# Softmax denominators of most heads inverted as 8 elements per partition, and spread back through DRAM

### Which function is being tuned?

```python
x = x + L0(gn(x)); x = x + L1(gn(x))          # x: (2, 256, 32, 32) float32
# both layers: 8 heads of 32 channels over t = 1024 positions
q, k, v = split(W_qkv @ gn(x) + b)
attn = softmax(q^T k / sqrt(32), axis=-1)      # 1024 x 1024 per head and image
out  = W_p @ (attn @ v) + b_p
```

### What does the change do?

For 26 of the 32 heads ("far": all but the last head of each iteration and heads 5 and 6 of the last iteration) the two reciprocals of 128x128 are replaced. ScalarE copies the denominators out of PSUM at (4, 0), a transfer lays the 1024 distinct values of four partitions out as 128x8, VectorE inverts those at (6, 0), a second transfer writes them to DRAM, and a third reads them back, each quarter repeated over 32 partitions. The product, the high part and the low part move to (1, 0), (1, 1) and (2, 0) of the head after, and the regrouping moves one head later with them. The other heads keep their order.

```diff
@@ -108,6 +108,9 @@
 FIRST_TRANSPOSE_AT = 5
 DEN_AT, TRANSPOSE_AT, EVAC_MAX_AT, INVERT_AT, NORMALIZE_AT = 3, 2, (2, 1), [(4, 0), (5, 0)], (5, 1)
 HIGH_OUT_AT, LOW_OUT_AT = (6, 0), (6, 1)
+DEN_COPY_AT, INVERT_COLUMNS_AT = (4, 0), (6, 0)
+FAR_NORMALIZE_AT, FAR_HIGH_OUT_AT, FAR_LOW_OUT_AT = (1, 0), (1, 1), (2, 0)
+DEN_COLS = 1024 // 128
 WARM_UP = 9
 LAST_ORDER = [0, 2, 1, 3]
@@ -132,6 +135,17 @@
         return [(2, k)]
     step = UNITS * h + k
     return [(p // UNITS - h, p % UNITS) for p in range(pieces_sent(step), pieces_sent(step + 1))]
+
+
+def far(i, h):
+
+    return h != HEADS - 1 and not (i == ITERS - 1 and h >= HEADS - 3)
+
+
+def head_back(i, h, back):
+
+    n = HEADS * i + h - back
+    return (n // HEADS, n % HEADS) if n >= 0 else None
 def at_step(table, part, where):
@@ -175,6 +189,11 @@
         psums = sb("psums", [P, 2, T])
         rden = sb("rden", [P, TQ])
+
+        den_rows = sb("den_rows", [P, TQ])
+        den_cols = sb("den_cols", [P, DEN_COLS])
+        inverse_cols = sb("inverse_cols", [P, DEN_COLS])
+        inverse = nc.dram_tensor("inverse_denominators", (T,), F32, kind="Internal").ap()
         head_out = sb("head_out", [P, 2, 2, TQ], F32R)
         attn = sb("attn", [P, 2, CT, T], F32R)
         max_part = sb("max_part", [P, 2, UNITS])
...
@@ -252,6 +276,13 @@
             if value > 0:
                 eng.wait_ge(s, value)
+
+        def fars_before(i, h):
+
+            return sum(far(a, b) for a in range(ITERS) for b in range(HEADS) if HEADS * a + b < HEADS * i + h)
+
+        def nears_before(i, h):
+            return HEADS * i + h - fars_before(i, h)
         def head_rows(h):
             return (h // SLOTS, slice(D * (h % SLOTS), D * (h % SLOTS) + D))
@@ -392,6 +423,28 @@
                 wait_all((av_mm, CHUNKS * (HEADS * i + HEADS - 1) + 4 * (j + 1)), (v_evac, 4 * (i + 1) + 4))
                 sp.dma_start(v_now[:, 4 * j:4 * j + 4, :], v_next[:, 4 * j:4 * j + 4, :]).then_inc(v_in[j], 16)
+            def denominators_to_columns(i, h):
+
+                n = fars_before(i, h)
+                sp.wait_ge(den_copied, n + 1)
+                wait(sp, cols_done, n)
+                sp.dma_start(den_cols[:, :], den_rows[0:P:D, :].rearrange("j (p e) -> j p e", e=DEN_COLS)).then_inc(den_in, 16)
+
+            def inverse_to_rows(i, h):
+
+                n = fars_before(i, h)
+                sp.wait_ge(cols_done, n + 1)
+                wait(sp, rden_in, 16 * n)
+                sp.dma_start(inverse.rearrange("(p e) -> p e", e=DEN_COLS), inverse_cols[:, :]).then_inc(inverse_out, 16)
+
+            def inverse_back(i, h):
+
+                n = fars_before(i, h)
+                sp.wait_ge(inverse_out, 16 * (n + 1))
+                wait(sp, product_done, HEADS * i + h)
+                sp.dma_start(rden[:, :], inverse.rearrange("(j o t) -> j o t", j=QUARTERS, o=1).broadcast_to((QUARTERS, D, TQ))
+                             ).then_inc(rden_in, 16)
+
             def store(img, k):
                 sp.dma_start(out_view[img, :, k // 2, HALF * (k % 2):HALF * (k % 2) + HALF],
@@ -410,15 +463,17 @@
                         shift(i + 1, 0)
                     if h == HEADS - 1 and not last:
                         take_values(i, 0)
-                    if h == 0:
-                        if not first:
-                            regroup(i - 1, HEADS - 1)
-                    elif h == 2:
-
-                        regroup(i, 0)
-                        regroup(i, 1)
-                    elif h > 2:
-                        regroup(i, h - 1)
+                    done = head_back(i, h, 2)
+                    if done and far(*done):
+                        regroup(*done)
+                    done = head_back(i, h, 1)
+                    if done and far(*done):
+                        denominators_to_columns(*done)
+                        inverse_to_rows(*done)
+                    elif done:
+                        regroup(*done)
+                    if done and far(*done):
+                        inverse_back(*done)
                     if last and h == 3:
                         for k in range(4):
@@ -564,6 +619,13 @@
                 act.wait_ge(product_done, HEADS * i + h + 1)
                 wait(act, attn_in[h % 2], 64 * (4 * i + h // 2))
                 nc.scalar.copy(head_out[:, h % 2, 0, :], acc[h % 2][:, 0:TQ]).then_inc(head_high, 1)
+
+            def copy_denominators(i, h):
+
+                n = fars_before(i, h)
+                act.wait_ge(den_mm, HEADS * i + h + 1)
+                wait(act, den_in, 16 * n)
+                nc.scalar.copy(den_rows[:, :], acc[h % 2][:, TQ:2 * TQ]).then_inc(den_copied, 1)
             def first_keys():
@@ -610,8 +672,14 @@
                                     for a in range(2):
                                         if steps[a] == (h, c, u):
                                             normalize(i + 1, half, (i + 1) % IMAGES, a)
-                            if (c, u) == HIGH_OUT_AT and (h > 0 or not first):
-                                head_out_high(*((i, h - 1) if h > 0 else (i - 1, HEADS - 1)))
+                            done = head_back(i, h, 2)
+                            if (c, u) == FAR_HIGH_OUT_AT and done and far(*done):
+                                head_out_high(*done)
+                            done = head_back(i, h, 1)
+                            if (c, u) == DEN_COPY_AT and done and far(*done):
+                                copy_denominators(*done)
+                            if (c, u) == HIGH_OUT_AT and done and not far(*done):
+                                head_out_high(*done)
                             if (c, u) == ((FIRST_TRANSPOSE_AT, 1) if first and h == 0 else EVAC_MAX_AT):
                                 if h + 1 < HEADS:
                                     evac_max(i, h + 1)
@@ -673,10 +741,19 @@
                 where = misc if n == HEADS * ITERS - 1 else acc[h % 2]
                 nc.vector.reciprocal(rden[:, cols], where[:, TQ:2 * TQ][:, cols]).then_inc(rden_done, 1)
+            def invert_columns(i, h):
+                n = fars_before(i, h)
+                dve.wait_ge(den_in, 16 * (n + 1))
+                wait(dve, inverse_out, 16 * n)
+                nc.vector.reciprocal(inverse_cols[:, :], den_cols[:, :]).then_inc(cols_done, 1)
+
             def product(i, h):
                 n = HEADS * i + h
-                dve.wait_ge(rden_done, 2 * (n + 1))
+                if far(i, h):
+                    dve.wait_ge(rden_in, 16 * (fars_before(i, h) + 1))
+                else:
+                    dve.wait_ge(rden_done, 2 * (nears_before(i, h) + 1))
                 if n == HEADS * ITERS - 1:
                     dve.wait_ge(av_mm, CHUNKS * HEADS * ITERS)
                 nc.vector.tensor_tensor(acc[h % 2][:, 0:TQ], acc[h % 2][:, 0:TQ], rden[:, :],
@@ -802,8 +879,17 @@
                                     norm_second(i + 1)
                                 if here == VAR_AT:
                                     norm_var(i + 1)
-                            if h > 0 or not first:
-                                done = (i, h - 1) if h > 0 else (i - 1, HEADS - 1)
+                            done = head_back(i, h, 2)
+                            if done and far(*done):
+                                if (c, u) == FAR_NORMALIZE_AT:
+                                    product(*done)
+                                if (c, u) == FAR_LOW_OUT_AT:
+                                    head_out_low(*done)
+                            done = head_back(i, h, 1)
+                            if done and far(*done):
+                                if (c, u) == INVERT_COLUMNS_AT:
+                                    invert_columns(*done)
+                            elif done:
                                 if (c, u) in INVERT_AT:
                                     invert_half(*done, INVERT_AT.index((c, u)))
                                 if (c, u) == NORMALIZE_AT:
```

More of the change, by code:

```diff
@@ L244, in attention_blocks @@
         rden_done = sem("rden_done")
+        den_copied = sem("den_copied")
+        den_in = sem("den_in")
+        cols_done = sem("cols_done")
+        inverse_out = sem("inverse_out")
+        rden_in = sem("rden_in")
         head_done = sem("head_done")
```

### Where does the old version spend its time?

The page is one execution under the profiler, slowest core; times in us unless marked ns, Lnnn a source line. Parts: engine busy times, 40 slices in busy tenths (PEclk is TensorE's granted clock), DMA queues, the critical chain, the costliest instruction groups (busy, mean ns, idle before and its releaser), DMA issues.

```text
span 587.9 us, 11215 instructions
## 1 busy us (share of the span) xinstructions
PE 551.4 (94%) x4146; PEld 339.5 (58%) x4146; DVE 450.0 (77%) x787; ACT 344.8 (59%) x666; POOL 490.8 (83%) x238
## 2 busy tenths in 40 slices
PE   3889899999999999999999999899999999999996
PEld 3766444566765565466666566456666556555554
DVE  3587898778778898669778888788778788887534
ACT  3514556756666545756666645776666555665681
POOL 3414788989999998979999999889899999989891
PEclk9998999999999999999999999999999999999999
DMA  7441221223333421333313333331224432333002
GB/s 295 84 96 36 56 55 46 59 62 73 72 73 99 88 66 40 72 73 73 69 42 86 95 73 73 73 73 37 55 57 109 109 72 55 87 100 68 20 20 90
DMA packets 23302, 43.74 MB, mean 74 GB/s; under 512 B 5840, under 2 KB 14288, under 8 KB 23248
## 3 DMA queue, kind: packets, MB, share of 16 engines
q1 hardware_dynamic: 23152, 42.76, 29.4%
q10 hardware_dynamic: 96, 0.26, 0.2%
HBM read 4.33 MB, written 2.10 MB: 11 GB/s over the span
## 4 chain that ended last, share of the span: by engine, by line
PE 73%; DVE 15%; ACT 4%; issue 3%; POOL 2%; DMA 2%; POOLq 0%; SPq 0%; DVEq 0%; ACTq 0%
PE score_q L909 20%; PE acc L935 18%; PE score_t L892 16%; PE misc L963 11%; DVE max_part L654 7%; DVE rden L674 4%; PE acc L952 4%; POOL psums L502 2%; ACT probs L602 2%; DVE qk L761 1%; PE acc L963 1%; DMA probs<-in_w 1%; PE score_t L963 1%; ACT xn_hi L556 1%; DVE acc L682 1%
## 5 line engine op out<-in xcount | busy, mean ns | idle before, releaser
L654 DVE TENSOR_REDUCE max_part<-score_q 128x1 f32<-128x512 f32 x512 | 329.1, 677 | 101.0 <-PE score_q L909 100.2
L502 POOL TENSOR_TENSOR psums<-psums,probs 128x1024 f32<-128x1024 f32 x160 | 381.5, 2385 | 21.7 <-ACT probs L602 0.7
L602 ACT ACTIVATE probs<-score_t 128x512 f32<-128x512 f32 x496 | 280.0, 598 | 198.9 <-PE score_t L892 193.7
L909 PE MATMUL score_q<-k_stack,q_stack 96*128 96x512 f32 x512 | 219.7, 434 | 11.6 <-DVE max_part L654 9.5
L892 PE MATMUL score_t<-q_stack,k_stack 97*128 97x512 f32 x496 | 202.7, 411 | 5.0 <-ACT probs L602 4.9
L909 PEld LDWEIGHTS score_q<-k_stack,q_stack 96*128 96x128 f32 x512 | 96.8, 190 | 88.9 <-issue 36.2
L935 PE MATMUL acc<-probs,v_now 128*32 128x256 f32 x2048 | 138.1, 387 | 0.0
L892 PEld LDWEIGHTS score_t<-q_stack,k_stack 97*128 97x128 f32 x496 | 94.1, 191 | 39.8 <-ACT probs L602 25.8
L502 POOL TENSOR_TENSOR psums<-probs 128x1024 f32<-128x1024 f32 x32 | 76.4, 2386 | 40.8 <-ACT probs L602 38.1
L935 PEld LDWEIGHTS acc<-probs,v_now 128*32 128x32 f32 x2048 | 53.8, 109 | 64.1 <-issue 37.4
L674 DVE RECIPROCAL rden<-acc 128x128 f32<-128x128 f32 x62 | 58.5, 946 | 11.6 <-PE acc L952 11.6
(11 more groups left out here) (130 smaller groups left out, 381.5 us busy)
## 6 DMA issues: line engine op xcount, KB each, us to landing
q_stack<-qk_hi SPq DMA_DIRECT2D x64, 128.0 KB, 2.3
k_stack<-qk_hi SPq DMA_DIRECT2D x62, 128.0 KB, 2.4
attn<-head_out SPq DMA_DIRECT2D x124, 64.0 KB, 2.0
q_stack<-qk SPq DMA_DIRECT2D x32, 128.0 KB, 2.4
k_stack<-qk SPq DMA_DIRECT2D x32, 128.0 KB, 2.4
v_now<-v_next SPq DMA_DIRECT2D x6, 512.0 KB, 3.1
xs<-in_x SPq DMA_DIRECT2D x4, 512.0 KB, 6.8
probs<-in_w SPq DMA_DIRECT2D x4, 512.0 KB, 6.9
```

Source lines behind the costliest of these rows:

```text
L502: nc.gpsimd.tensor_tensor(total, probs[:, 0, :] if a == 1 else total, probs[:, a, :], ALU.add).then_inc(sum_done, 1)
L602: nc.scalar.activation(probs[:, c, HALF * u:HALF * u + HALF], score_bank(i, h, c, u)[:, :], ACT.Exp, scale=SCALE).then_inc(exp_done, 1)
L654: nc.vector.tensor_reduce(max_part[:, h % 2, k:k + 1], score_q[(UNITS * h + k) % MAXBANKS][:, :], AX_X, ALU.max, negate=True).then_inc(max ...
L909: nc.tensor.matmul(score_q[g % MAXBANKS][:, :], q_stack[0:PARTS, slot, P * c:P * c + P], k_stack[0:PARTS, slot, HALF * u:HALF * u + HALF], ...
```

### What were the times without the change?

| | us |
|---|---|
| median of 3 runs | 589.17 (587.94 to 590.02) |
| profiled execution, its own time | 590.08 |
| its span | 587.9 |
| TensorE (PE) busy | 551.4 (94%) |
| GpSimd (POOL) busy | 490.8 (83%), of it 457.9 in sums of 2.39 each |
| VectorE (DVE) busy | 450.0 (77%), of it 329.1 in row maxima |
| ScalarE (ACT) busy | 344.8 (59%) |

### What did the forecast say?

The prediction saw no single bound: TensorE carries most of the chain, VectorE's reciprocals some, with GpSimd close behind. GpSimd's rest allowed 15 us, of which 60%, 9 us, was taken: 589 - 9 = 580 us, range 571 to 591.

### Did it help?

The kernel now needs 2.2% more time.

The changed kernel takes 604.33 us (median of 4 runs, 598.64 to 607.38) against 588.56 for the kernel before beside it. The ratio is put at 1.0216, with a 95% interval of 1.0168 to 1.0264; the two medians alone divide to 1.027, just outside it. By either the kernel became slower, where 580 us was forecast, and the time lies outside the range of 571 to 591. The profiled run is the fastest of the four (598.64, span 596.4), so its trace shows the loss at its smallest.

A forecast was written before the change was run, and what follows sets the result against it.

The forecast's parts named there:

- The round trip sits off the chain if it is in time: From the inversion at step 6 to the next head's step 1 product, the DRAM transfers fit and add nothing to the chain.
- A write and a read of 2.0 us each: DRAM legs priced like the regroup, about 5.5 us with issue, within 6.4 us (6 of 16 half-steps of a head).
- GpSimd's rest: GpSimd's idle time around heads 2 to 4, about 3.8 us an iteration, caps the gain at 15 us; 60% taken, 9.
- the chain passes to VectorE's reciprocals once in every head: In each head the chain leaves TensorE once for VectorE, which runs two reciprocals with the maxima between them.
- the 23.5 us that the reciprocals hold on the chain: VectorE's reciprocals hold 4% of the 587.9 us chain, so at most about 23 us are to be won.
- The strongest way to the other side: DRAM legs of 3 us or more stall VectorE a microsecond per far head, giving 600 us; slower by over 0.3%: 0.16.

### Why was the prediction wrong?

It forecast 580 us from 589, and the kernel took 604.33. The main cause is the order of SyncE's queue in head 7 of three iterations: the first denominator transfer (of head 6) stands there behind the transfer of the next iteration's values, which waits for TensorE, and behind four regrouping transfers. In the iteration looked at it was issued 5.67 us after the denominators were ready (315.95 to 321.62), VectorE stood 4.2 us before the small reciprocal, TensorE did 0.51 us of work in 3 us, and its granted clock then fell to 0.50, the 1.2 GHz level. With nothing changed but the values' transfer put behind the denominator transfers, the kernel came to 1.0008 of the time before instead of 1.0216, about 0.0208 x 589 = 12 us; with only head 6 of those iterations given back its old reciprocals and the queue left alone, to 0.9989.

- *"The round trip sits off the chain if it is in time"*, counted from the inversion at step 6. This step failed first. The sum began at the inversion and took for granted that its operand would be there, so it put the wait of the first transfer at nothing. That transfer starts only when what stands ahead of it in the queue has been issued, and the program shows the values' transfer there. The Trainium skill, "DMA: Bandwidth & Descriptors", section "Anatomy of one DMA — SWDGE (gpsimd) path", says that a semaphore is waited for on the issuing sequencer before dispatch, not in the DMA engines. The trace agrees: the denominator transfer was issued late and then landed in 1.85 us.
- *A write and a read of 2.0 us each, about 5.5 us with issue, in 6.4 us of room.* The term was mis-sized. The write leg took 1.4 us, but the read back 4.1 to 4.7 us on most pieces of the chain, so together some 6 us. The room was over-sized too: it was worked out for a head of 17 us, and in the kernel before the last iteration's intervals from head 2 to head 6 are 13.5 to 15.3 us long, which leaves 5.0 to 5.8 us. The product waited 14.7 us in 12 heads, 6.5 us of it for four heads of the last iteration. The price was read from a regrouping of 64 KB within the chip, for a read of 128 KB from DRAM. Starting the inversion half a step earlier, on top of the new queue order, took 7 us more away (591.63 to 584.58 us). The Trainium skill, "DMA: Bandwidth & Descriptors", section "Rules for kernel authors", advises to issue a DMA early and wait late; the trace agrees, as the waits for the read back fell from 19.7 to 5.2 us.
- *GpSimd's rest caps the gain at 15 us, of which 60%, 9 us.* Right in part, and the size too large: with the reciprocals cut to 4 columns and nothing transferred, the kernel before gains 6.6 us (591.0 to 584.41). The interval from step 2 of head 7 to step 2 of the next head fell from 16.7 to 16.2 us, but the next such interval grew from 16.3 or 16.7 to 16.9 or 17.2, where TensorE waited for GpSimd's sums: there GpSimd was the limit. From head 3 to head 7 of the first three iterations the intervals did not move at all (for instance 18.34 us with and without). The forecast took it that the chain passes to VectorE's reciprocals once in every head, which it does not; in the kernel before its chain of waits holds (start us, us, what):
```profile
251.71 0.51 ACT probs L602
...
313.58 0.57 issue
314.15 0.95 DVE rden L674
```
From 252.3 to 313.5 us, some 61 us, every piece is TensorE's. There TensorE sets the pace by itself, and a shorter VectorE gives nothing. So the 23.5 us that the reciprocals hold on the chain of the kernel before (4% of 587.9) could not be had.
- *The strongest way to the other side: each DRAM leg 3 us or more, a stall in every far head, 600 us.* The time came out near, by luck, as the reason was mostly another: the write leg was short, and three stalls at the first transfer cost more than the twelve at the third.

The shares add up: 6.6 us gained by smaller reciprocals, against about 12 us lost to the queue order and 7 us to the late round trip, leave 12 us of loss; the ratio of 1.0216 is 12.7 us. The last two were measured one on top of the other. With both mended, the changed kernel takes 584.58 us, as long as the kernel before with its reciprocals cut (584.41): then it gives all that smaller reciprocals are worth.

### What carries over to other kernels?

Before work is moved to a transfer, list everything that stands ahead of it in the same queue, with what each waits for; a wait that was harmless while nothing urgent stood behind it becomes a stall of the engine whose next instruction needs the late transfer. Look at the one iteration in which the queue carries something extra, not at the usual one. Before paying for a cheaper operation, cut it down in place and time it: here that run would have said that at most about 1% was to be won.

### What did the runs show of the hardware?

- The read back, 128 KB out of 4 KB of DRAM with each quarter repeated over 32 partitions, took 4.1 to 4.7 us from issue to landing on most pieces of the chain, while transfers of 128 KB within the chip (q_stack) landed in 2.3 us in the kernel before and in 3.1 us beside it in the changed one. Bytes read from DRAM rose from 4.33 to 7.74 MB, which is what 26 x 128 KB adds, so the repeats were read from DRAM each time. Two reads behind which nothing was issued until they had landed took 3.37 and 4.12 us in the last iteration, with the mean busy share of the 16 DMA engines at 0.27 or less, so the read exceeds 2.3 us without loads behind it, too. Whether DRAM, the repeats or that few DMA engines were busy makes it so was not separated. From the pages of the kernel before (first two lines) and of the changed one:
```profile
HBM read 4.33 MB, written 2.10 MB: 11 GB/s over the span
...
q_stack<-qk_hi SPq DMA_DIRECT2D x64, 128.0 KB, 2.3
...
q_stack<-qk_hi SPq DMA_DIRECT2D x64, 128.0 KB, 3.1
```
- A reciprocal of 128x8 takes 0.19 us against 0.95 for 128x128. Read from the accumulator like the large one, a reciprocal of 128x4 takes 0.17 us. By the line through these two sizes (0.17 and 0.95), an estimate, a column costs about 6.2 ns and about 0.15 us do not depend on the columns, so most of the small one is a fixed cost.
- Three stops of TensorE per run go with a wider spread: where 22 runs of the kernel before lie within 5.1 us, the four runs of the changed kernel took 598.64, 602.46, 606.2 and 607.38 us at mean granted clocks of 0.985, 0.977, 0.974 and 0.971. How much of the 8.7 us between them is the clock and how much what lowers it was not separated.
